# Attention scores of a gated cross-attention block as three f16 products instead of one f32 product, with TensorE's batch loop written out

### Which function is being tuned?

```python
def _L0_xattn_ref(tgt, memory, ...):
    x = _ln(tgt + sa, ln1_g, ln1_b)            # sa: attention to oneself only
    d = Cx // H                                # 16
    qh = (x @ wq.T + bq).reshape(Bx, N, H, d).transpose(0, 2, 1, 3)
    kh = (memory @ wk.T + bk).reshape(Bx, -1, H, d).transpose(0, 2, 1, 3)
    vh = (memory @ wv.T + bv).reshape(Bx, -1, H, d).transpose(0, 2, 1, 3)
    a = softmax(einsum('bhnd,bhmd->bhnm', qh, kh) / sqrt(d), axis=-1)
    ca = einsum('bhnm,bhmd->bhnd', a, vh).transpose(0, 2, 1, 3).reshape(Bx, N, Cx)
    ca = ca @ mha_out_w.T + mha_out_b
    x = _ln(x + ca, ln2_g, ln2_b)
    ff = relu(x @ lin1_w.T + lin1_b) @ lin2_w.T + lin2_b
    return _ln(x + ff, ln3_g, ln3_b)
x = x + tanh(g_xattn[0]) * _L0_xattn_ref(_layernorm(x), ctx, ...)
x = x + tanh(g_ffn[0]) * _L0_ffn_ref(_layernorm(x), ...)   # four layers of four experts
```

### What was edited?

The keys are copied out of PSUM twice by ScalarE, once as f16 and once as f32, and GpSimd takes the difference (`k_lo`) where it made the f16 copy before; there is one f32 buffer instead of two. The query is split in the same way (`q16`, `q_lo`). Each f32 matmul of the scores becomes three f16 matmuls: `k_lo` with `q16`, `k16` with `q16`, `k16` with `q_lo`. On TensorE, the first third of the keys of batch b+2 is made behind the third scores of batch b instead of ahead of them, and TensorE's batch loop is written out for all 32 batches.

```diff
--- before.py
+++ after.py
@@ -112,8 +112,9 @@
             at[0] += words
             return v if dt is f32 else v.bitcast(dt)
 
-        k32 = [early(NKEY + 4) for i in range(2)]
+        k32 = early(NKEY + 4)
         k16 = [early((NKEY + 4) // 2, f16) for i in range(2)]
+        k_lo = [early((NKEY + 4) // 2, f16) for i in range(2)]
         v_own = [early(KT * 2 * P).rearrange("p (t h w) -> p t h w", t=KT, h=HEADS) for i in range(2)]
         probs = [early(GT * QW).rearrange("p (s n) -> p s n", s=STRIPS) for i in range(2)]
 
@@ -123,7 +124,7 @@
         t_lo = [sb(f"t_lo{i}", [P, NKEY], f16) for i in range(2)]
         qo = sb("qo", [P, B, PAIR])
         q16 = [sb(f"q16_{i}", [P, PAIR], f16) for i in range(2)]
-        q32 = [sb(f"q32_{i}", [P, PAIR]) for i in range(2)]
+        q_lo = [sb(f"q_lo{i}", [P, PAIR], f16) for i in range(2)]
         part_max = sb("part_max", [P, STRIPS, GROUPS])
         neg_max = sb("neg_max", [P, STRIPS])
         shift16 = [sb(f"shift16_{i}", [P, PAIR], f16) for i in range(2)]
@@ -187,11 +188,11 @@
 
         y_tr, y_tr_evac, sa_mm, sa_added, z_tr, z_tr_evac = (sem(n) for n in ("y_tr", "y_tr_evac", "sa_mm", "sa_added", "z_tr", "z_tr_evac"))
 
-        q_mm, q_done, q16_done, q32_done = sem("q_mm"), sem("q_done"), sem("q16_done"), sem("q32_done")
+        q_mm, q_done, q16_done, qlo_done = sem("q_mm"), sem("q_done"), sem("q16_done"), sem("qlo_done")
 
 
         kv_split, t_cast, t_split = sem("kv_split"), sem("t_cast"), sem("t_split")
-        k_mm, k_done, k16_done, v_mm, v_done = (sem(n) for n in ("k_mm", "k_done", "k16_done", "v_mm", "v_done"))
+        k_mm, k_done, k16_done, klo_done, v_mm, v_done = (sem(n) for n in ("k_mm", "k_done", "k16_done", "klo_done", "v_mm", "v_done"))
         max_mm, max_read, neg_ready, shift_mm, shift_ready = (
             sem(n) for n in ("max_mm", "max_read", "neg_ready", "shift_mm", "shift_ready"))
         score_mm, prob_done, pv_mm, o_copied = (sem(n) for n in ("score_mm", "prob_done", "pv_mm", "o_copied"))
@@ -440,11 +441,12 @@
 
                     pool.wait_ge(k_done, b * GROUPS + (r + 1))
                     keys = slice(r * KW, (r + 1) * KW)
-                    T(k16[par][:, keys], k32[par][:, keys], ones32[:, 0:1].to_broadcast([P, KW]), mul).then_inc(k16_done, 1)
-                    if r == 0:
+                    T(k_lo[par][:, keys], k32[:, keys], k16[par][:, keys], sub).then_inc(klo_done, 1)
+                    if r == 1:
                         pool.wait_ge(q_done, b // CB + 1 if is_int(b) else CHUNKS)
                         nc.gpsimd.tensor_copy(q16[par][:, :], one(qo, b)[:, 0:PAIR]).then_inc(q16_done, 1)
-                nc.gpsimd.tensor_copy(q32[par][:, :], one(qo, b)[:, 0:PAIR]).then_inc(q32_done, 1)
+                        pool.wait_ge(q16_done, b + 1)
+                T(q_lo[par][:, :], one(qo, b)[:, 0:PAIR], q16[par][:, :], sub).then_inc(qlo_done, 1)
 
             def sequence(b, par):
                 if not (is_int(b) and b >= B - 2):
@@ -579,7 +581,11 @@
 
                 for r in range(r0, r1):
                     act.wait_ge(k_mm, b * GROUPS + (r + 1))
-                    nc.scalar.activation(k32[par][:, r * KW:(r + 1) * KW], bank[K_BANKS[r]][:, 0:KW], ACT.Copy, scale=1.0 / WS).then_inc(k_done, 1)
+                    psum_keys, keys = bank[K_BANKS[r]][:, 0:KW], slice(r * KW, (r + 1) * KW)
+                    nc.scalar.activation(k16[par][:, keys], psum_keys, ACT.Copy, scale=1.0 / WS).then_inc(k16_done, 1)
+                    if not is_int(b, 0):
+                        act.wait_ge(klo_done, (b - 1) * GROUPS + (r + 1))
+                    nc.scalar.activation(k32[:, keys], psum_keys, ACT.Copy, scale=1.0 / WS).then_inc(k_done, 1)
 
             def value_copy(b, par, g0=0, g1=GROUPS):
 
@@ -1105,7 +1111,8 @@
             def scores(b, par, g):
 
                 if g == 0:
-                    pe.wait_ge(q32_done, b + 1)
+                    pe.wait_ge(qlo_done, b + 1)
+                    pe.wait_ge(klo_done, b * GROUPS + GROUPS)
                     pe.wait_ge(shift_ready, b + 1)
                 if not (is_int(b, 0) and g == 0):
 
@@ -1116,10 +1123,12 @@
                                      shift16[par][rows, None, :].to_broadcast([SR, GT, PAIR]), start=True, stop=False)
                 for i in range(GT):
                     t = GT * g + i
-                    for st in range(STRIPS):
-                        rows = slice(st * SR, (st + 1) * SR)
-                        last = mm(bank[st][0:KP, i * PAIR:(i + 1) * PAIR], k32[par][rows, t * KP:(t + 1) * KP],
-                                  q32[par][rows, :], False, i == GT - 1)
+                    terms = (k_lo, q16), (k16, q16), (k16, q_lo)
+                    for n, (k, q) in enumerate(terms):
+                        for st in range(STRIPS):
+                            rows = slice(st * SR, (st + 1) * SR)
+                            last = mm(bank[st][0:KP, i * PAIR:(i + 1) * PAIR], k[par][rows, t * KP:(t + 1) * KP],
+                                      q[par][rows, :], False, i == GT - 1 and n == 2)
                 last.then_inc(score_mm, 1)
 
             def weighted(b, par, g, ring, i0=0, i1=GT):
@@ -1258,11 +1267,11 @@
                     pe.wait_ge(v_done, b * GROUPS + (GROUPS + 2))
                     value_tiles(b + 1, 1 - par, 2)
                     maxima(8)
+
+                scores(b, par, 2)
                 if keys:
                     pe.wait_ge(v_done, b * GROUPS + 2 * GROUPS)
                     key_rows(b + 2, par, 0)
-
-                scores(b, par, 2)
                 if more:
                     maxima(10)
                 weighted(b, par, 1, 1 - par)
@@ -1280,7 +1289,8 @@
                 if keys:
                     key_rows(b + 2, par, 2)
 
-            seq_pairs(pe, sequence)
+            for b in range(B):
+                sequence(b, b % 2)
             weighted(B - 1, 1, 2, 1)
             pe.wait_ge(inv_ready, B - 1)
             swap_sums(B - 1)
```

### Where does the old version spend its time?

One profiled execution on the slowest core, in us unless ns is written; L12 is line 12 of the kernel. 1 busy time (PEld: TensorE's weight loads), 2 busy tenths in 40 slices (PEclk: granted clock), 3 DMA queues, 4 the chain that ended last, 5 costly groups with the idle time before them and its releaser, 6 DMA issues.

```text
span 959.2 us, 38133 instructions
## 1 busy us (share of the span) xinstructions
PE 883.7 (92%) x16376; PEld 639.1 (67%) x16376; DVE 632.5 (66%) x1324; ACT 588.9 (61%) x783; POOL 587.0 (61%) x843
## 2 busy tenths in 40 slices
PE   3679999999999999999997776999999999999997
PEld 2337666766766766776775342777777877787776
DVE  6445666666666666666664464788878787887765
ACT  4415655665556565566563454877767776777774
POOL 7543655655655655665566156898878887987120
PEclk9959999999999999999999888999999999999999
DMA  8001111011111111111102000000101010000000
GB/s 281 33 33 35 36 65 64 32 64 64 35 61 64 40 57 64 52 44 64 32 1 90 0 1 1 2 8 40 45 1 45 1 45 2 2 0 1 12 10 20
DMA packets 10272, 37.10 MB, mean 39 GB/s; under 512 B 1112, under 2 KB 4824, under 8 KB 9184
## 3 DMA queue, kind: packets, MB, share of 16 engines
q1 hardware_dynamic: 9776, 35.39, 10.9%
q10 hardware_dynamic: 432, 0.81, 0.3%
HBM read 35.28 MB, written 0.92 MB: 38 GB/s over the span
## 4 chain that ended last, share of the span: by engine, by line
PE 82%; DVE 6%; ACT 6%; POOL 2%; issue 2%; DMA 1%; SPq 0%; ACTq 0%; DVEq 0%; POOLq 0%
PE psum L1031 68%; PE psum L1138 9%; PE psum L1115 3%; ACT q_region L588 2%; ACT q_region L693 1%; DVE q_region L954 1%; ACT q_region L698 1%; DVE stats L737 1%; ACT z_tm L569 1%; DMA x_tm<-in_x 1%; DVE part_max L779 1%; POOL ln_scale L383 1%; PE psum L1308 1%; DVE y_tm L974 1%; PE psum L1053 0%
## 5 line engine op out<-in xcount | busy, mean ns | idle before, releaser
L779 DVE TENSOR_REDUCE part_max<-psum 112x1 f32<-112x500 f32 x384 | 242.6, 673 | 132.0 <-PE psum L1031 132.0
L443 POOL TENSOR_TENSOR q_region<-q_region,ones 128x500 f16<-128x500 f32 x96 | 97.8, 1019 | 198.1 <-ACT q_region L582 198.0
L619 ACT ACTIVATE q_region<-psum 125x1792 f32<-125x1792 f32 x96 | 159.8, 1665 | 88.6 <-PE psum L1031 88.6
L954 DVE TENSOR_TENSOR q_region<-q_region 128x1792 f16<-128x1792 f32 x64 | 136.2, 2128 | 82.0 <-ACT q_region L698 81.8
L693 ACT ACTIVATE q_region<-psum,b_fold 128x448 f32<-128x448 f32 x256 | 145.4, 632 | 70.2 <-PE psum L1031 68.8
L1031 PE MATMUL psum<-q_region 128*112 128x128 f16 (+2 forms) x1920 | 168.5, 246 | 0.0
L1031 PEld LDWEIGHTS psum<-q_region 128*112 128x112 f16 (+1 forms) x1920 | 128.3, 124 | 31.4 <-issue 0.8
L698 ACT CAST q_region<-q_region 128x1792 f16<-128x1792 f32 x64 | 107.9, 1686 | 2.0
L1138 PE MATMUL psum<-q_region 125*32 125x56 f32 x6144 | 102.4, 215 | 1.7 <-issue 1.7
L1138 PEld LDWEIGHTS psum<-q_region 125*32 125x32 f32 x6144 | 83.3, 110 | 27.5 <-issue 25.0
L1031 PEld LDWEIGHTS psum<-q,q_region 32*125 32x125 f32 x3072 | 101.5, 187 | 0.1
(11 more groups left out here) (173 smaller groups left out, 1658.6 us busy)
## 6 DMA issues: line engine op xcount, KB each, us to landing
t<-in_ctx_t SPq DMA_DIRECT2D x32, 750.0 KB, 4.2
w_raw<-in_w SPq DMA_DIRECT2D x8, 1024.0 KB, 4.7
x_tm<-in_x SPq DMA_DIRECT2D x4, 224.0 KB, 6.9
out<-x_tm SPq DMA_DIRECT2D x4, 224.0 KB, 2.5
squares_s<-in_squares ACTq DMA_DIRECT2D x1, 576.0 KB, 5.0
dense_s<-in_dense SPq DMA_DIRECT2D x1, 512.0 KB, 11.3
rows_s<-in_rows ACTq DMA_DIRECT2D x1, 201.0 KB, 6.9
b_raw<-in_b SPq DMA_DIRECT2D x8, 2.0 KB
```

The source lines that it names most:

```text
L443: T(k16[par][:, keys], k32[par][:, keys], ones32[:, 0:1].to_broadcast([P, KW]), mul).then_inc(k16_done, 1)
L619: nc.scalar.activation(probs[ring][0:KP, :, :], psum[0:KP, 0:STRIPS, 0:QW], ACT.Exp).then_inc(prob_done, 1)
L779: V.tensor_reduce(out=part_max[0:PAIR, st, r:r + 1], in_=bank[M_BANKS[k]][0:PAIR, 0:KW], axis=AX.X, op=ALU.max).then_inc(max_read, 1)
L954: V.tensor_tensor(h_lo[par], h32[par], h_hi[par], sub).then_inc(hlo_done, 1)
```

### How fast was the old version?

| | |
|---|---|
| median of 3 runs | 963.0 us (962.79 to 963.07) |
| the profiled execution: time, span | 960.99 us, 959.2 us |
| granted TensorE clock, mean of the span | 0.975 |
| TensorE matmuls busy | 883.7 us (92%), 16376 |
| VectorE, ScalarE, GpSimd busy | 632.5 us, 588.9 us, 587.0 us |
| chain that ended last, by engine | PE 82%, DVE 6%, ACT 6%, POOL 2%, issue 2% |
| from 240 to 360 us: PE, DVE, ACT, POOL busy | 117.24, 76.35, 71.98, 70.31 us of 120 |

### What was predicted before the run?

TensorE was taken to set the time, 14.26 us a batch nearly without idle time. From 963 us, 15 for the scores and 9 for the covered wait came off and 5 for ScalarE was added: 944 us, range 928 to 978 us.

### Did it help?

The kernel now needs 2.2% more time.

The changed kernel takes 983.7 us (median of 4 runs, 982.15 to 985.12) beside 962.9 us before: a ratio of 1.0216, 95% interval 1.0198 to 1.0233. It is about 21 us slower, where 944 us was forecast. The profiled execution has a span of 982.4 us, 23.2 us more than before.

The account below looks back on a forecast made before the run.

Parts of the forecast that it names:

- faster scores: TensorE's scores: 48 f16 matmuls at 14.5 ns take 0.70 us a third, 0.16 us less; 15 us over 96 thirds.
- a covered wait: TensorE's first key third: its 0.28 us wait for ScalarE's last value copy is covered behind the third scores; 9 us.
- the sum's list of what the change adds: Added costs: ScalarE's three more key copies a batch stay under the period; 0.15 us a batch given back, 5 us.
- one charge, 0.15 us a batch for exponentials behind two key copies: ScalarE: third exponentials stand behind two key copies, delaying the next batch's second scores; 0.15 us a batch, 5 us.
- GpSimd's pieces keep their size: GpSimd's work in each batch: its pieces stay as long as before; no cost entered in the sum.
- The rival that a matmul in strips costs 27 ns by its weight load: TensorE's scores: 1.29 us a third, 41 us more over 96, about 995 us; slower of any kind had 0.19.
- Writing the loop out I price at nothing: TensorE's batch loop: writing it out costs nothing, since no pause shows at the batch boundaries.

### Why was the prediction wrong?

**The main cause.** The forecast was 19 us less than before, from faster scores and a covered wait; the kernel became 21 us slower. Of the 23.2 us that the profiled span grew, 9.1 us lie ahead of the batches, 7.1 us in them and 7.0 us behind the last. The gain was forecast for the batches, and there the forecast was missed by most: from the first batch to the last they took 453.6 us, where 446.5 - 19 = 427.5 us was forecast, 26 us more. There it was taken by a new wait of 0.89 us a batch: GpSimd's cast of the query to f16 was moved from behind the first key third to behind the second, and TensorE needs it for the next batch's maxima. With that cast alone moved back a third, a batch fell from 14.45 to 13.78 us and the time from 983.7 to 972.5 us. (Of these 11.2 us the traces show 7.3 us in the batches; 3.6 us lie behind the last one, where moving the cast changes nothing.) Ahead of the batches the single f32 key buffer made ScalarE wait 4.77 us and TensorE 6.04 us; with two buffers alone the first batch began 5.8 us earlier and the kernel took 979.9 us.

**The step that failed** was the sum's list of what the change adds. It held one charge, 0.15 us a batch for exponentials behind two key copies, and said of GpSimd only that "GpSimd's pieces keep their size". They do, nearly (1.14 us beside 1.02 us for a third), but the sizes were not the question. The diff changes the third behind which the cast stands, and that line was not followed to who waits for it. The term was put at nothing and was worth 0.67 us a batch, more than the 0.48 us that the scores gave.

**The gain of the scores was right.** 0.70 us a third was forecast from the weighted sum's rate of 14.5 ns per instruction, and 0.70 us was measured, beside 0.86 us before. The rival that a matmul in strips costs 27 ns by its weight load, 1.29 us a third, fell. (Its sum of about 995 us left out the forecast's own 5 us for ScalarE; with them it is 1000 us.) The time came out on the slower side, but not in this way.

**The moved key third was right, as far as the trace shows.** TensorE's wait of 0.28 us for the values, ahead of the first key third, no longer shows; the move was not run by itself. With the cast's wait removed, a batch of 13.78 us stands against 14.27 - 0.48 - 0.28 + 0.15 = 13.66 us by the forecast's own terms. The charge of 0.15 us for ScalarE was near in size and wrong in place: no wait for an exponential shows, but TensorE idles 0.21 us ahead of the first maxima, until ScalarE's last key copy has ended.

**The start was left out.** The prediction counted 32 equal batches and nothing ahead of them. There the one buffer that batches 0 and 1 share met a GpSimd that was in another sum for 4.49 us. The clock of 1.2 GHz behind the stand of 6.04 us made this stretch slower, but the kernel before had it too: its granted clock was 0.50 from 52 to 72 us, and with two buffers the mean from 60 to 80 us was still 0.52. The Trainium skill, "TensorE: Matmul & The Clock Gate", Part 1, says that the throttled state is the default and that activity releases it; the trace agrees, with 0.50 granted behind the 6.04 us of stand, and 1.00 in the batches.

**"Writing the loop out I price at nothing" was right of the kernel before and missed what it does here.** With the loop alone written out, the kernel before took 964.2 us, 1.0018 of its time. But the changed kernel with TensorE's loop kept took 1082.1 us, with every second batch at 19.8 to 22.8 us and a stand of 2.86 us at the turn of the loop. The loop's turn of two batches has 830 matmuls then, 734 before, each with a weight load. The cause is the length of the turn: with the loop kept, the cast moved back and two f32 buffers, the kernel took 1064.2 us with all three products of the scores and 951.8 us with one of them left out, and the instruction bytes fell from 2.70 to 0.75 MB. So the written-out loop is what saves the longer scores from the fetch at each turn, 98 us. It doesn't save all. With the cast alone moved back and the code written out, pauses and the low clock behind them lengthened nine batches by 12.8 us in all (1.3 us in the changed kernel, at 14.45 us a batch), more than half of the 21 us that moving the cast should have brought, and this kernel stayed 1% slower than the one before.

The Trainium skill, "Runtime: NRT & Kernel Launch", Instruction fetch mechanics, says that TensorE's instruction memory takes 2048 instructions and is refilled in blocks of 256, and that a taken branch stalls when its target lies outside the current window of two blocks. The stall agrees with the 2.86 us at the turn. The window of two blocks doesn't agree: the turn of 734 matmuls and as many weight loads is longer than that, and yet it ran 14 turns without a stand at the turn and with 0.75 MB fetched in the whole kernel, beside 1.98 MB written out. Nor does the size of 2048 instructions tell the two loops apart: 830 matmuls with their weight loads are fewer too, and they were fetched anew.

**What stays open.** Behind the last shift 7.0 us more were measured, and no one cause is shown. In the last batch a pause of 2.36 us and half clock behind it are seen, but with the cast moved back the pause is 2.62 us and the stretch 3.6 us shorter. By the transposes behind the attention the change has lost 3.7 us, and the kernel before with its loop written out 2.3 us. The layers behind them took between 427.6 and 431.4 us in the eight kernels traced, though no edit touches them, and the other 3.3 us lie in that spread. The first batch still begins 3.3 us later with two f32 buffers than before; 2.8 us of that are there by the time ScalarE copies the normalised rows' transposes (42.69 us, 39.85 before), after ScalarE has made six copies of batch 0's keys instead of three. Which part of the 2.8 us these copies cost was not separated. That the pauses in the written-out code are waits for instructions is argued and not shown.

### What carries over to other kernels?

When a diff moves a small piece on an engine off the critical path, find who waits for it and what now stands in front of it: a cast of 0.3 us placed one step later cost 0.67 us a batch, more than the 0.48 us that the new scores saved. Follow a shared buffer also through the first turns, where the engines are in other work than in the steady state. When a loop's body grows, compare the bytes of the instruction queue before and after: between 734 and 830 matmuls a turn (each with a weight load) this loop went from free (962.6 us, 964.2 us written out) to 98 us dearer than written-out code.

### What was not expected of the hardware?

- A loop on TensorE has a length at which its instructions stop being kept: 0.75 MB fetched and equal batches of 14.27 us at 734 matmuls a turn, 2.70 MB and every second batch at 19.8 to 22.8 us at 830. Where between the two it lies was not measured.
- A written-out stream of 415 matmuls in 13.78 us is paused now and then, five times by 0.75 to 2.19 us in the batches of one execution, in the case shown right behind a context load at 297 GB/s. The clock of 1.2 GHz that can follow makes it dearer: one batch went from 13.78 to 17.07 us by a pause of 2.19 us. At 367 matmuls in 14.20 us no such pause was seen between the first and the last shift.
- ScalarE's key copies lay just behind TensorE's own work: with a third fewer score matmuls and a loop without pauses a batch stayed at 13.78 us on average, TensorE then waiting 0.44 to 0.53 us ahead of each first maxima for a key copy, where it idled 0.21 us with all three products.
